# Sixty-four stationary columns for a block of four rows, and a first tile that is settled alone

**Profiler page.** How to read it: one execution, slowest core, us unless ns; L and a number is a source line. 1 busy time by engine, 2 the same in 40 slices (tenths; PEclk the granted TensorE clock), 3 DMA queues, 4 the chain that set the end, 5 groups by cost and what they waited for, 6 DMA issues and landing times. The chain is left out here.

```text
span 260.4 us, 8017 instructions; the slowest of 8 cores (256.9 to 260.4 us)
## 1 busy us (share of the span) xinstructions
PE 242.8 (93%) x2999; PEld 169.4 (65%) x2999; DVE 188.7 (72%) x469; ACT 149.5 (57%) x321; POOL 132.4 (51%) x151
## 2 busy tenths in 40 slices
PE   7798999999999999996899999999889999999792
PEld 7676664565656565784465867865667666785582
DVE  0778996989998979168699878566595989644241
ACT  1394317567577558701468579546578757934433
POOL 8201723576984666932578658407135558734010
PEclk9689957999999999999799999999999999999997
DMA  6996000000000000000021100010100010201000
GB/s 139 296 348 225 8 0 1 3 3 4 3 4 0 3 4 3 3 3 0 3 63 43 23 3 23 3 43 1 43 20 3 3 42 15 52 3 41 3 0 25
DMA packets 3902, 9.77 MB, mean 38 GB/s; under 512 B 647, under 2 KB 1451, under 8 KB 3610
## 3 DMA queue, kind: packets, MB, share of 16 engines
q1 hardware_dynamic: 3722, 8.94, 12.1%
q10 hardware_dynamic: 144, 0.33, 0.5%
HBM read 6.57 MB, written 0.30 MB: 26 GB/s over the span
## 5 line engine op out<-in xcount | busy, mean ns | idle before, releaser
L1044 ACT ACTIVATE second<-bank 128x464 f32<-128x464 f32 x80 | 39.8, 563 | 26.7 <-PE bank L686 23.1
L1543 POOL TENSOR_TENSOR third<-second 128x580 f32<-128x580 f32 x30 | 42.5, 1416 | 24.5 <-ACT second L1044 11.3
L1255 DVE TENSOR_REDUCE max_part<-bank 116x1 f32<-116x512 f32 x80 | 50.3, 681 | 4.9 <-PE bank L656 4.4
L1559 POOL TENSOR_TENSOR first<-first 128x512 f32<-128x512 f32 (+1 forms) x20 | 25.6, 1281 | 17.8 <-DVE first L1384 17.8
L685 PE MATMUL bank<-q,k 128*128 128x464 f16 (+1 forms) x128 | 32.1, 302 | 0.0
L686 PE MATMUL bank<-q,k 128*128 128x464 f16 (+1 forms) x128 | 32.0, 300 | 0.0
L801 PE MATMUL bank<-ffn,rows_hT 128*128 128x512 f32 (+1 forms) x60 | 31.4, 626 | 0.5 <-DVE rows_hT L1369 0.5
L1566 POOL TENSOR_TENSOR first<-first,local_rinv 128x512 f32<-128x512 f32 (+1 forms) x20 | 20.6, 1042 | 10.0 <-DVE local_rinv L1405 9.2
L1573 POOL TENSOR_TENSOR local_diag<-mask,local_neg_max 128x256 bf16<-128x256 bf16 (+1 forms) x20 | 12.5, 634 | 24.3 <-DVE local_neg_max L1410 24.2
L152 PE MATMUL bank<-ones 128*128 128x128 f32 x122 | 19.4, 323 | 1.1 <-DVE ones L1184 1.1
L685 PEld LDWEIGHTS bank<-q,k 128*128 128x128 f16 x128 | 13.1, 103 | 11.3 <-issue 5.1
(11 more groups left out here) (187 smaller groups left out, 515.6 us busy)
## 6 DMA issues: line engine op xcount, KB each, us to landing
ffn<-in_ffn SPq DMA_DIRECT2D x2, 1668.0 KB, 16.5
...
```

The costliest lines, as they stand in the source:

```text
L1044: act.activation(out, of, ACT.Exp).then_inc(bank.free, 1)
L1255: dve.tensor_reduce(max_part[0:T, u % 2, t, j:j + 1], bank.data[0:T, :], AX.X, ALU.max, negate=True).then_inc(bank.free, 1)
L1543: pool.tensor_tensor(sums[:, SLOT[u, n], :], before, probs[:, part[k + 1], :], ALU.add).then_inc(sum_step, 1)
L1559: pool.tensor_tensor(both, both, flat(rot_sin[0:t.w, t.two, i]), ALU.add).then_inc(added[i], 1)
```

**Old kernel.**

| | before |
|---|---|
| median of 3 runs | 261.75 us (261.24 to 262.21) |
| the profiled execution | 262.26 us, span 260.4 us |
| TensorE matmul (PE) busy | 242.8 us, 93% of the span, 2999 instructions |
| TensorE weight load (PEld) busy | 169.4 us, 65% |
| VectorE (DVE) busy | 188.7 us, 72% |
| ScalarE (ACT) busy | 149.5 us, 57% |
| GpSimd (POOL) busy | 132.4 us, 51% |
| granted TensorE clock, mean of the profiled core | 0.954 |

**Task.**

```python
h = layernorm(x) * (1 + ca) + sa
x = x + ga * attn(h)                       # 8 heads over 1024 rows, low-rank q, k, v
h = layernorm(x) * (1 + cb) + sb           # "norm": the rows that the layers start from
for l in range(2):                         # local layers, 8 heads of 64
    t = shift_token(h)                     # half of the columns come from the row before
    q, k, v = split(t @ wqkv)
    q, k = rotary_xpos(l2norm(q) * qs, l2norm(k) * ks)
    h = h + local_attention(q, k, v) @ wo  # windows of 64 rows; each looks at its own and the one before
    t = layernorm(shift_token(h)) * lg + lb
    a, g = split(t @ w1 + b1)
    h = h + (a * gelu(g)) @ w2 + b2
x = x + gb * h
```

**Modification.** In short tiles the maxima, the shift and the weighting now use `t.whole`, two blocks of 64, where they used `t.blocks`, of 64 and 4; the rows behind the 68th are written in PSUM and not read. The last stack's output matmuls come in three parts, and the first tile's statistics and root are taken ahead of those of the other four. The normalised row is made by two fused instructions of VectorE, `(x - mean) * scale`, which needs no root, and `* rstd + shift`; before, it took three, and GpSimd did two of them for four of the five tiles. Eight keep-warm matmuls ahead of `absorb_q` are dropped and seven are put ahead of `turn1`. The first tile's rotation waits for both layers' tables. The tables `AT` and `BANKS` are new throughout, so the order of steps on each engine and the banks differ in every stage.

```diff
+        self.whole = [slice(c * WIN, (c + 1) * WIN) for c in range(BLOCKS)]
...
+LAST_PARTS = (range(0, 1), range(1, NTL - 1), range(NTL - 1, NTL))
+SETTLE = (range(0, 1), range(1, NTL))
+parts_of = lambda stack: LAST_PARTS if stack + 1 == H // STACK else PARTS
...
-                    keep_warm(pe, g, bank.data, 4)
+                    keep_warm(pe, g, bank.data, 11)
...
-                keep_warm(pe, g, bank.data, 8)
...
-                for c, b in enumerate(t.blocks):
-                    n, v = b.stop - b.start, 0 if first[c] else 1
+                for c, b in enumerate(t.whole):
+                    v = 0 if first[c] else 1
                     for r in range(2):
-                        pe.matmul(out(r, b), eye[half[r], 0:n], g.mask[half[r], v:v + 1, :].to_broadcast([WIN, PAIRS, KEYS]), start=True, stop=False)
+                        pe.matmul(out(r, b), eye[half[r], :], g.mask[half[r], v:v + 1, :].to_broadcast([WIN, PAIRS, KEYS]), start=True, stop=False)
                 for p in range(PAIRS):
-                    for c, b in enumerate(t.blocks):
+                    for c, b in enumerate(t.whole):
...
-                for c, b in enumerate(t.blocks):
+                for c, b in enumerate(t.whole):
                     n = b.stop - b.start
                     mm = pe.matmul(grid[:, :, b], g.mask[0:t.w, 2 + c, :], diag[0:t.w, t.two, r, :, 0:n], start=False, stop=(c == BLOCKS - 1))
...
-                    for c, b in enumerate(t.blocks):
+                    for c, b in enumerate(t.whole):
                         value = (v_cross, v_own)[c]
                         mm = pe.matmul(bank.data[b.start:b.stop, n * VW:(n + 1) * VW], lprobs[:, t.two, h % 2, h // 2, b], value[:, t.slot, h, :],
...
+            def centre(t):
+
+                w = WIDTHS[t]
+                dve.wait_ge(stat2_done, 2 * SETTLE[min(t, 1)].stop)
+                dve.scalar_tensor_tensor(out=g.r[0:w, t, :], in0=g.x[0:w, t, :], scalar=g.mv2[0:w, t, 0:1], in1=g.mod[0:w, 2, :],
+                                         op0=ALU.subtract, op1=ALU.mult).then_inc(centred, 1)
+
             def norm(t):
 
                 row, w = g.r[0:WIDTHS[t], t, :], WIDTHS[t]
-                dve.wait_ge(rstd_step2, 3)
-                dve.tensor_scalar(row, g.x[0:w, t, :], g.mv2[0:w, t, 0:1], g.rstd2[0:w, t:t + 1], ALU.subtract, ALU.mult).then_inc(normed, 1)
-                if t == 0:
-                    dve.wait_ge(normed, 1)
-                    dve.tensor_tensor(row, row, g.mod[0:w, 2, :], ALU.mult).then_inc(r_step, 1)
-                    dve.wait_ge(r_step, 1)
-                    dve.tensor_tensor(row, row, g.mod[0:w, 1, :], ALU.add).then_inc(rows_ready, 1)
+                dve.wait_ge(rstd_step2, 3 * min(t, 1) + 3)
+                dve.wait_ge(centred, t + 1)
+                dve.scalar_tensor_tensor(out=row, in0=row, scalar=g.rstd2[0:w, t:t + 1], in1=g.mod[0:w, 1, :], op0=ALU.mult, op1=ALU.add).then_inc(rows_ready, 1)
...
-                dve.wait_ge(rope_done, 2 * t.l + i + 1)
+                dve.wait_ge(rope_done, 2 * DEPTH if t.n == 0 else 2 * t.l + i + 1)
...
-            def modulate(t):
-                row, w = g.r[0:WIDTHS[t], t, :], WIDTHS[t]
-                if t > 0:
-                    pool.wait_ge(normed, t + 1)
-                    pool.wait_ge(rows_ready, t)
-                    pool.tensor_tensor(row, row, g.mod[0:w, 2, :], ALU.mult).then_inc(r_step, 1)
-                    pool.wait_ge(r_step, t + 1)
-                    pool.tensor_tensor(row, row, g.mod[0:w, 1, :], ALU.add).then_inc(rows_ready, 1)
```

More of the change, by code:

```diff
@@ L161 @@
     mod_cols_out=(9.65,),
-    wq_rope=(14.49,),
-    wq_rope_low=(15.69,),
+    wq_rope=(14.03,),
+    wq_rope_low=(15.57,),
     absorb_q=(12.69,),
-    wq_hi=(15.64,),
-    wq_low=(16.47,),
-    k_three=(19.21,),
+    wq_hi=(15.18,),
+    wq_low=(16.35,),
+    k_three=(19.66,),
     silu_cb=(12.97,),
[L169 to L176, removed]
@@ L177 @@
-    roots=(113.30,),
-    deviations=(113.87,),
-    stats=(7.25, 11.75),
[L180 to L211, removed]
@@ L235 @@
[L235 to L243, removed]
@@ L262 @@
-    kT_low=(127.19, 131.43, 142.20, 152.48, 162.08, 174.88, 185.06, 196.75, 202.38, 215.82),
-    qT_out=(126.69, 130.94, 140.74, 153.48, 162.87, 172.49, 185.56, 197.25, 203.37, 214.29),
-    kT_out=(127.68, 131.93, 144.06, 152.98, 163.16, 175.38, 186.05, 197.75, 202.88, 216.89),
-    maxima=(127.89, 132.30, 143.10, 154.07, 162.96, 175.73, 186.05, 197.93, 203.46, 216.32),
-    score=(128.46, 133.18, 145.11, 155.18, 166.06, 176.29, 187.58, 198.49, 204.08, 217.69),
-    oT=(137.66, 138.60, 154.68, 160.62, 171.18, 190.23, 192.99, 211.51, 212.84, 222.56),
@@ L268 @@
-    oT_out=(138.32, 139.26, 155.34, 161.28, 171.70, 190.95, 193.65, 212.17, 213.50, 223.35),
-    proj=(139.04, 139.97, 157.15, 161.99, 172.33, 191.93, 194.36, 213.53, 214.44, 223.85),
-    x_out=(140.63, 141.08, 159.66, 163.17, 173.45, 193.57, 195.47, 214.64, 215.56, 224.97),
-    move=(123.72, 125.72, 127.72, 147.03, 158.86, 169.49, 176.52, 192.09, 202.03, 216.76),
-    maximum=(129.18, 129.79, 132.98, 133.79, 143.78, 145.71, 154.75, 155.36, 164.35, 165.16, 176.76, 177.36, 186.84, 187.45, 198.66, 200.58,
-             204.15, 205.36, 217.00, 217.61),
@@ L295 @@
-    down=(152.61, 177.74, 184.41, 208.90, 227.89, 231.60),
-    r_out=(154.25, 179.37, 186.63, 218.56, 229.52, 232.52),
-    send=(219.03, 230.00, 232.87),
-    up=(147.35, 148.26, 149.17, 169.82, 171.42, 173.25, 179.58, 180.18, 202.07, 205.40, 206.32, 221.46, 222.80, 225.43, 229.30, 229.68),
-    gelu=(149.58, 150.33, 170.96, 172.99, 182.14, 206.15, 206.90, 222.60, 223.94, 229.91),
-    hidden=(150.85, 151.28, 175.32, 175.75, 182.93, 207.42, 207.85, 225.17, 226.84, 230.69))
+    rows_out=(26.86,),
@@ new lines @@
+    values=(18.64,),
+    values_out=(21.07,),
+    absorb_out=(28.30,),
+    bias_add=(27.09,),
+    gains=(43.25,),
+    gate_output=(54.85,),
+    gate_down=(64.74,),
+    stats=(7.25, 11.75),
+    root=(9.21, 13.28),
+    newton1=(9.78, 13.85),
+    down_q=(14.59, 15.09),
+    cq_hi=(16.18, 17.24),
+    cq_low=(17.15, 17.77),
+    down_k=(16.40, 17.45),
+    k_hi=(17.62, 18.52),
+    k_low=(18.35, 20.39),
+    k_two=(18.36, 19.26),
+    mod_rows=(25.40, 26.02),
+    gate=(35.35, 47.17),
+    absorb=(27.22, 27.65),
@@ new lines @@
+    bias=(21.85, 23.28),
+    shift=(29.70, 35.58),
+    shift_add=(34.64, 38.71),
+    gain_up=(63.31, 140.33),
+    statistics=(110.66, 112.77),
+    roots=(111.13, 114.06),
+    deviations=(111.74, 114.65),
+    xn=(10.47, 10.73, 10.98, 11.24, 11.50, 14.54, 14.80, 15.05, 15.31),
+    turn1=(11.69, 12.38, 15.76),
+    modulate1=(12.60, 13.72, 16.61),
+    rope=(90.61, 92.46, 100.45, 105.70),
+    query=(18.39, 18.59, 24.33, 21.27, 34.14, 35.53, 39.59, 45.66, 51.26, 56.60, 62.02, 58.52, 72.01, 74.34, 82.30, 90.41),
@@ new lines @@
+    query_hi=(19.11, 20.24, 24.75, 21.54, 35.72, 36.27, 41.64, 46.45, 52.73, 57.48, 63.93, 59.20, 72.42, 74.61, 83.43, 90.68),
+    query_lo=(19.81, 21.41, 28.21, 27.89, 37.80, 38.39, 43.75, 46.85, 54.27, 58.49, 66.11, 60.02, 78.17, 75.08, 84.89, 92.63),
+    join=(28.12, 38.62, 47.08, 58.72, 67.91, 76.52, 86.53, 96.85),
+    rows=(28.73, 41.76, 48.16, 59.81, 68.58, 77.58, 87.03, 97.33),
+    place=(29.92, 42.24, 49.29, 60.29, 69.31, 78.32, 87.76, 97.80),
+    invert=(50.83, 60.25, 72.24, 82.62, 85.48, 97.15, 104.22, 107.44),
@@ new lines @@
+    share=(52.48, 62.51, 73.90, 83.71, 87.22, 98.24, 105.32, 108.53),
+    pair=(21.54, 24.80, 20.96, 22.98, 20.71, 32.60, 28.39, 32.35, 26.69, 28.13, 42.33, 40.67, 38.49, 42.07, 38.23, 50.56, 48.47, 56.71,
+          44.16, 54.24, 53.99, 57.82, 60.12, 62.92, 62.66, 67.19, 65.64, 67.45, 69.92, 70.18, 76.48, 74.04, 79.72, 77.90, 79.98, 93.62,
+          87.34, 90.94, 87.59, 93.87),
+    reduce=(22.85, 23.45, 26.48, 25.88, 24.66, 22.24, 25.27, 24.06, 27.29, 21.64, 34.03, 34.75, 30.01, 30.61, 32.82, 33.43, 31.83, 29.40,
[4 rows of a table added]
@@ new lines @@
+    scores=(32.91, 35.13, 33.34, 34.33, 38.79, 39.79, 39.19, 40.22, 33.74, 34.73, 45.71, 46.54, 44.46, 46.94, 47.33, 47.73, 45.26, 44.86,
[4 rows of a table added]
+    exps=(33.55, 36.98, 34.81, 35.27, 40.27, 40.72, 39.81, 41.18, 34.35, 36.53, 47.90, 47.21, 45.07, 50.04, 48.83, 48.38, 45.99, 45.53,
[4 rows of a table added]
+    values_of=(40.97, 41.22, 42.63, 42.88, 41.46, 43.12, 43.37, 43.61, 48.78, 52.71, 53.20, 50.26, 52.95, 49.27, 49.52, 53.44, 59.03, 60.92,
[3 rows of a table added]
+    sums=(43.86, 49.02, 49.76, 50.01, 53.69, 57.02, 57.27, 57.52, 63.71, 63.96, 64.21, 64.46, 72.99, 73.24, 73.49, 73.74, 83.47, 83.72,
+          83.97, 84.22, 89.86, 90.11, 91.25, 96.05, 98.62, 98.87, 103.51, 103.76, 105.72, 105.97, 106.22, 106.47, 106.72, 106.97),
@@ new lines @@
+    sum_up=(37.69, 46.37, 41.89, 45.00, 48.60, 50.74, 52.11, 53.48, 59.21, 57.85, 61.95, 60.58, 66.11, 67.72, 69.56, 70.93, 78.46, 79.83,
+            77.09, 81.19, 86.51, 85.15, 87.88, 89.25, 94.98, 96.35, 97.71, 99.08, 102.97, 104.34),
```

(201 more changed lines are left out.)

47 lines of the change are left out of this document (removed), and 30 rows, old and new, of tables (exps, reduce, scores, values_of).

**Estimate beforehand.** The prediction took TensorE, busy for 93% of the span, to bound the kernel where the change acts. It summed 3.7 + 1.7 + 1.8 = 7.2 us, from 261.75 us to 254.5 us, with a range of 251.0 to 259.0 us.

**Outcome.** Run time went down by 5.6%.

| | before | after |
|---|---|---|
| median | 261.9 us (261.24 to 262.21) | 247.31 us (246.2 to 247.92) |
| ratio, with its 95% interval | | 0.9441 (0.94 to 0.9483) |
| span of the profiled execution | 260.4 us | 245.1 us |
| spans of the eight cores | 256.9 to 260.4 us | 240.5 to 245.1 us |
| PE busy | 242.8 us | 230.6 us |

The medians are of four runs each. The kernel is 14.6 us faster, twice the 7.2 us that were forecast. TensorE has 12 us less work and is still busy for 94% of the span, as the first lines of the page of the kernel after show.

The account below looks back on a forecast made before the run.

Parts of the forecast that it names:

- The mechanism of the narrow block: Short tiles: alternating 64 and 4 columns, 32 weighting matmuls take 3.76 us against 1.08 us; 64 in both restores side-by-side pairs.
- The sum for the short tiles: Maxima and weighting: 2.68 + 1.06 = 3.7 us less per short tile, counted as 3.7 us last and 1.7 us first layer.
- the second term: First layer's short tile: other tiles' work surrounds it, so 1.7 of its 3.7 us was counted.
- The first tile settled alone: Ahead of the first layer: settling the first tile alone saves an estimated 2.5 us, of which 1.8 us should stay.
- the early part: From first output matmul to first transposition, 5.8 us before: an estimated 2.5 us comes off that path.
- the part that stays: Ahead of the first layer: 1.8 us of the 2.5 us remains, as nearly full VectorE takes over GpSimd's scale and shift.
- The redrawn order: All stages: the new order can move waits about; not priced, given as why the range is wide upwards.
- The strongest rival of the forecast: Tile stages: TensorE waits for VectorE and ScalarE, losing more than short tiles give; 264.5 us, chance of slower by over 0.5% 0.08.

**Why the direction was right and the size was wrong.**

The forecast was 7.2 us of gain and a range that ended at 251.0 us; the kernel took 247.31 us, 14.6 us less than before. The main cause is what was named first: in the short tiles the matmuls of the maxima and the weighting alternated between 64 and 4 stationary columns and so ran one width after the other. With 64 columns in both blocks as the only change to the kernel before, it took 254.29 us against 262.58 us, 8.3 us less; with the narrow block put back into the changed kernel, 7.4 us of its gain were lost. What missed was the sum: it took 5.4 us for the short tiles, which gave 7.4 to 8.3, and put at nothing a second cause, two swapped waits of ScalarE, worth 4.75 us by themselves and 3.4 us on top of the 64 columns.

**The mechanism of the narrow block: right.** It was read from the old trace alone, by setting one tile beside another: the same 32 weighting matmuls held the chain for 1.08 us in a whole tile and 3.76 us in the short one, and 16 of the maxima 0.22 against 1.28 us, although one matmul took no longer. After the change they took 1.15 and 0.22 us. The changed kernel with 32 columns in the second block was as slow as with 4 (255.56 and 255.29 us, the 32 matmuls 3.96 and 3.77 us), while 48 matmuls of 32 columns among themselves took 1.66 us in the first part; so of the widths tried only equal ones ran side by side, and the slow part is the change of width. The Trainium skill, "TensorEngine Tiling (Array Packing)", section "Tiling Modes", says that "Changing tiling mode (not just tile) drains the TensorE", and lists 128x64 and 128x32 as different modes. The traces agree: about 0.24 us passed from one width to the next, where equal widths started a pair every 0.06 us.

**The sum for the short tiles, 3.7 us on the last path and 1.7 us in the first layer: the second term was too small.** The forecast assumed that half of the first layer's saving would be lost in the work around it. With 64 columns as the only change, the stretch between two output additions that holds the first layer's short tile shrank from 15.8 to 11.9 us, and that of the second layer from 14.2 to 10.7 us. TensorE was busy for 15.7 of the first stretch's 15.9 us on the slowest core before, so nearly all that it did less there, the kernel finished sooner; a discount of half had no row behind it. The forecast also left out the mask's four matmuls, which alternated in width too: 0.67 us in the short tile before and 0.34 us after. The true term for both tiles is 7.4 to 8.3 us, not 5.4.

**The first tile settled alone, an estimate of 2.5 us of which 1.8 us stay: the early part came near, the part that stays did not.** The first transposition came 1.9 us sooner after the first output matmul. But by the addition of the second tile's attention output only 0.4 us of it was left (35.9 us after the last reciprocal of the first part before, 35.5 us after; medians of the cores). What became of the rest shows in the stretches from 121 to 135 us (busy times of PE, PEld, DVE, ACT, POOL, then the granted clock), first of the kernel before:

```profile
121.00:125.00 4.00, 2.07 (x6) 1.08 (x7) 2.26 (x8) 0.87 (x2) 2.44 (x6) 0.88 0.00 0
125.00:130.00 5.00, 5.00 (x12) 2.19 (x11) 3.92 (x9) 1.79 (x5) 2.54 (x4) 0.76 0.01 3
130.00:135.00 5.00, 5.00 (x21) 2.87 (x20) 4.93 (x13) 3.39 (x8) 3.29 (x4) 1.00 0.23 55
```

and of the kernel after:

```profile
121.00:125.00 4.00, 3.66 (x11) 1.60 (x11) 3.91 (x11) 2.47 (x5) 0.13 (x1) 1.00 0.10 23
125.00:130.00 5.00, 4.91 (x25) 2.92 (x24) 4.90 (x11) 1.67 (x6) 4.51 (x4) 1.00 0.26 59
130.00:135.00 5.00, 3.15 (x48) 1.88 (x50) 4.84 (x12) 3.41 (x8) 2.74 (x3) 1.00 0.14 33
```

The forecast called VectorE nearly full in this stretch already before; it was busy for 2.26 of 4 and 3.92 of 5 us, and full only from 130 us on. Now it is full from 121 us on and TensorE waits for it, 1.2 us at one place alone. By these rows the early start was paid back in a queue on VectorE, which also took over GpSimd's two row operations; no run settled the tile alone and left those to GpSimd, so this is argued and not shown. The change did remove the dip of TensorE's clock there: the core before was granted 0.88 and 0.76 in the first two stretches, which is 3.4 us at the 1.2 GHz level, after 1.7 us of idle waiting for the first rows; all eight cores show this dip before and none after.

**The redrawn order: not priced in the forecast, 2.8 us together with the first tile and everything else.** The changed kernel without the 64 columns and without the swapped waits took 259.77 us, 2.8 us less than the kernel before. By the traces (medians of the cores) 1.5 us of it lies ahead of the layers, where the last reciprocal of the first part ends at 111.1 us instead of 112.6, the 0.4 us named above follow, and 0.6 us lies behind. The 1.5 us is uncertain: within the one execution before, that reciprocal ended between 111.0 and 114.5 us, depending on the core. Whether the moved keep-warm matmuls or the order brings this was not tried. The strongest rival of the forecast, a new order that makes TensorE wait for VectorE and ScalarE and eats more than the short tiles give, did not come about.

**What the forecast left out: two swapped waits, worth 4.75 us by themselves.** Ahead of the Gelu of a feed-forward gate the kernel waited for the previous group's gate to be read and then for the gate's own matmul; the change writes the wait for the matmul, the long one, first. In the built programs the wait written first stays on the Gelu, and the one written last stands at the load of the Gelu table. Before, that was the wait for the matmul, and 9.7 us of idle time stood ahead of the six loads; after, it is a wait that is long over, and 0.1 us stands there. With this swap as the only change the kernel took 257.83 us against 262.58 us; added to the 64 columns it took it from 254.29 to 250.88 us. The trace of the swap alone shows 4.0 of its 4.75 us, in three places: 1.3 us ahead of the last product, 2.3 us in which TensorE had waited for ScalarE's copies behind Gelu, and 0.4 us in the last product itself, whose stretch had been granted a clock of 0.53 after 2.25 us of idle time. The chain that ended last, in the kernel before, had shown it:

```profile
244.64 1.18 issue
245.83 0.84 ACT third L1167 x2
...
254.58 2.25 issue
256.83 1.25 PE bank L942 x6
```

The first gap is a table load ahead of the Gelus, the second the load and the Gelus ahead of the last product. The forecast named the chain of waits, looked at its long pieces and not at its gaps, and passed over an edit that looked like tidying and is not among the lines of the diff above. The Trainium skill, "ScalarE: Activation LUTs", section "What ACT_TABLE_LOAD costs", gives about 1283 ns for a load; the traces agree, 1283 ns for each of the six. The same section of the Trainium skill adds about 1380 ns of drain to every switch of the set, and there the traces differ and decide: in the changed kernel 0.1 us of idle time stood ahead of all six loads, and in the kernel before the last group's first Gelu started 0.02 us after its load.
